# Making the last chunk's outputs as rows on top of the transposed accumulator, with the norms divided anew among the engines

### Which function is being tuned?

```python
# x: normalised tokens, g: gates of each image
h = relu(einsum('bsd,bfd->bsf', x, W1m) + b1m[:, None, :])
out = einsum('bsf,bdf->bsd', h, W2m) + b2m[:, None, :]
res = x + out
mu = res.mean(axis=-1, keepdims=True)
var = res.var(axis=-1, keepdims=True)
return (res - mu) * rsqrt(var + LN_EPS) * lng + lnb
# and the caller: h = h + _L0_ffn_ref(_layernorm(h), ...)
```

### What was edited?

In the last chunk TensorE no longer makes outputs with features on partitions. For each tile of tokens it transposes the accumulator of the chunks before into a PSUM bank (`start` with the first transpose, no `stop`) and adds to the same bank the three products of the hidden units (now the stationary operand) with 512 columns of the weights. So VectorE's last additions to `acc` go. Six banks serve four images in turn; images 2 and 3 wait until ScalarE has read the banks of images 0 and 1. VectorE takes the statistics of all four images from PSUM. Image 0 is normalised by ScalarE out of PSUM and multiplied and added by GpSimd. Images 1 and 2 are centred and multiplied by the gain in place in PSUM by VectorE, scaled by ScalarE and added by GpSimd; image 3 is done by VectorE alone. The epsilon comes in as the bias of the square root.

```diff
-        def turned_bank(b, t):
-            return (NT * b + t) % 2 if b < B - 2 else ((2, 3, 0), (4, 5, 6))[b - B + 2][t]
+        def rows_bank(b, t):
+            return ((0, 1, 4), (5, 6, 7))[b % 2][t]
...
-                        sp.wait_ge(*((y_ready, NT * b + t + 1) if b < B - 2 else (last_ready, NT * (b - B + 2) + t + 1)))
+                        sp.wait_ge(*((y_ready, NT * b + t + 1) if b < LATE else (last_ready, t + 1)))
...
-                def turn_rows(b):
-
-
-                    pe.wait_ge(added, 2 * (B * (CHUNKS - 1) + b) + 2)
-                    if b == 0:
-
-                        pe.wait_ge(low, first_unit(CHUNKS - 1) + units(CHUNKS - 1))
+                def output_rows(b):
+
+                    c = CHUNKS - 1
+                    pe.wait_ge(low, first_unit(c) + units(c))
+                    pe.wait_ge(pool_low, B * (c - 1) + b + 1)
+                    pe.wait_ge(hid_low, B * c + b + 1)
+
+                    pe.wait_ge(added, 2 * (B * (c - 1) + b) + 2)
+                    slot = (B * c + b) % HIDDEN_SLOTS
                     for t, (at, n) in enumerate(TILES):
-                        if turned_bank(b, t) < 2 and NT * b + t >= 2:
-
-                            pe.wait_ge(turned, min(NT * b + t, NT * (B - 2)) - 1)
+                        if b == 0 and t == 2:
+
+                            pe.wait_ge(added, 2 * (B * c - 1) + 1)
+                        if b == 1 and t == 0:
+                            pe.wait_ge(added, 2 * B * c)
+                        if b == 2:
+
+                            pe.wait_ge(scaled, t + 1)
+                        if b == 3:
+                            pe.wait_ge(scaled, NT + t + 1)
+                        bank = ps[0:n, rows_bank(b, t), :]
                         for dc in range(DC):
-                            m = pe.transpose(ps[0:n, turned_bank(b, t), dc * P:(dc + 1) * P],
-                                             acc[:, b, dc, at:at + n], ident[:])
-                        m.then_inc(accT_mm, 1)
+                            pe.matmul(ps[0:n, rows_bank(b, t), dc * P:(dc + 1) * P], acc[:, b, dc, at:at + n], ident[:],
+                                      start=(dc == 0), stop=False, is_transpose=True, skip_group_check=True)
+                        for k, (wk, hk) in enumerate(PARTS):
+                            m = pe.matmul(bank, hid[:, slot, hk, at:at + n], w2[c % 2][:, wk, b, :],
+                                          start=False, stop=(k == 2), skip_group_check=True)
+                        m.then_inc(rows_mm, 1)
...
-                        outputs(c, b)
-                        if not more and b:
-                            turn_rows(b - 1)
-                turn_rows(B - 1)
+                        if more:
+                            outputs(c, b)
+                        else:
+                            output_rows(b)
...
-                        act.wait_ge(ff2_mm, 2 * (turn - HIDDEN_SLOTS) + 2)
+                        before = turn - HIDDEN_SLOTS - B * (CHUNKS - 1)
+                        act.wait_ge(*((rows_mm, NT * before + NT) if before >= 0 else (ff2_mm, 2 * (turn - HIDDEN_SLOTS) + 2)))
...
-                def copy_rows(b):
+                def root_of_variance(b):
+                    act.wait_ge(moments_ready, b + 1)
+                    nc.scalar.activation(std[b][:], moments[b][:, :, 1], ACT.Sqrt, bias=epsilon[:]).then_inc(std_ready, 1)
+
+                def normalise_rows(b):
+                    act.wait_ge(rstd_ready, b + 1)
                     for t, (at, n) in enumerate(TILES):
-                        act.wait_ge(accT_mm, NT * b + t + 1)
-                        sums_out = {"accum_out": row_sums[b][0:n, t:t + 1]} if b < B - 2 else {}
-                        nc.scalar.activation(y[b][0:n, t, :], ps[0:n, turned_bank(b, t), :], ACT.Copy,
-                                             **sums_out).then_inc(turned, 1)
-
-
-                unused = [sums[t // 2][:, t % 2 * 2:t % 2 * 2 + 2].rearrange("p b d -> p (b d)") for t in range(NT)]
-
-                def square_rows(b):
-                    act.wait_ge(centred, b + 1)
-                    act.wait_ge(pool_low, B * (CHUNKS - 1))
-                    if b:
-                        act.wait_ge(squared_rows, NT * b)
+                        nc.scalar.activation(y[b][0:n, t, :], ps[0:n, rows_bank(b, t), :], ACT.Identity,
+                                             bias=shifts[0:n, t:t + 1], scale=rstd[b][0:n, t:t + 1]).then_inc(scaled, 1)
+
+                def scale_rows(b):
+                    act.wait_ge(rstd_ready, b + 1)
                     for t, (at, n) in enumerate(TILES):
-                        nc.scalar.activation(unused[t][0:n], y[b][0:n, t, :], ACT.Square,
-                                             bias=centres[b][0:n, t:t + 1],
-                                             accum_out=squares[b][0:n, t:t + 1]).then_inc(squared_rows, 1)
-
-                def normalise_rows(b):
-                    act.wait_ge(shifted, b + 1)
-                    for t, (at, n) in enumerate(TILES):
-                        nc.scalar.activation(y[b][0:n, t, :], y[b][0:n, t, :], ACT.Identity, bias=shifts[b][0:n, t:t + 1],
+                        act.wait_ge(gained, NT * (b - 1) + t + 1)
+                        nc.scalar.activation(y[b][0:n, t, :], ps[0:n, rows_bank(b, t), :], ACT.Copy,
                                              scale=rstd[b][0:n, t:t + 1]).then_inc(scaled, 1)
-
-                def root_of_variance(b):
-                    ready, done, count = (var_ready, std_ready, b + 1) if b < B - 2 else (late_var, late_std, b - B + 3)
-                    act.wait_ge(ready, count)
-                    nc.scalar.activation(std[b][:], var_eps[b][:], ACT.Sqrt).then_inc(done, 1)
 
                 made = 0
 
@@ -1368,16 +1366,12 @@
                             pool_high_part(*sum_of)
                         make_products(before + rest)
                         if not more and b == 1:
-                            copy_rows(0)
-                        if not more and b == 2:
-                            copy_rows(1)
-                square_rows(0)
-                root_of_variance(0)
-                normalise_rows(0)
-                square_rows(1)
+                            root_of_variance(0)
...
+                            normalise_rows(0)
+                root_of_variance(1)
+                scale_rows(1)
                 root_of_variance(2)
-                root_of_variance(1)
-                normalise_rows(1)
+                scale_rows(2)
                 root_of_variance(3)
...
                     pool.wait_ge(h2_ld[b], 16 * NT)
                     for t, (at, n) in enumerate(TILES):
                         pool.wait_ge(scaled, NT * b + t + 1)
                         if b == 0:
                             nc.gpsimd.tensor_tensor(y[b][0:n, t, :], y[b][0:n, t, :], norm_gain[0:n, :], ALU.mult).then_inc(multiplied, 1)
                             pool.wait_ge(multiplied, t + 1)
-                        else:
-                            pool.wait_ge(multiplied_late, t + 1)
                         nc.gpsimd.tensor_tensor(h2[b][0:n, t, :], h2[b][0:n, t, :], y[b][0:n, t, :],
...
-                def rows_of(b, t, n):
-                    return y[b][0:n, t, :] if b < B - 2 else ps[0:n, turned_bank(b, t), :]
-
-
-                def centre(b):
-                    dve.wait_ge(turned, NT * b + NT)
-                    dve.tensor_scalar(centres[b][:], row_sums[b][:], -1.0 / D, None, ALU.mult).then_inc(centred, 1)
-
-                def variance(b):
-                    dve.wait_ge(squared_rows, NT * b + NT)
-                    dve.tensor_scalar(var_eps[b][:], squares[b][:], 1.0 / D, LN_EPS, ALU.mult, ALU.add).then_inc(var_ready, 1)
+                def statistics(b):
+                    for t, (at, n) in enumerate(TILES):
+                        dve.wait_ge(rows_mm, NT * b + t + 1)
+                        mine.done(dve.bn_stats(stats[b][0:n, t, :], ps[0:n, rows_bank(b, t), :]))
+                    mine.settle()
+                    for t, (at, n) in enumerate(TILES):
+                        aggregate = dve.bn_aggr(moments[b][0:n, t, :], stats[b][0:n, t, :])
+                        if t < NT - 1:
+                            mine.done(aggregate)
+                        else:
+                            aggregate.then_inc(moments_ready, 1)
+                    mine.settle()
+                    dve.wait_ge(moments_ready, b + 1)
 
                 def shift(b):
+                    mine.done(dve.tensor_tensor(centres[:], zeros[:], moments[b][:, :, 0], ALU.subtract))
                     dve.wait_ge(std_ready, b + 1)
                     mine.done(dve.reciprocal(rstd[b][:], std[b][:]))
                     mine.settle()
-                    dve.tensor_tensor(shifts[b][:], centres[b][:], rstd[b][:], ALU.mult).then_inc(shifted, 1)
-
-                def statistics(b):
```

(89 more changed lines are left out.)

### Where does the old version spend its time?

How to read it: one execution, slowest core, us unless ns; L and a number is a source line. 1 busy time by engine, 2 the same in 40 slices (tenths; PEclk the granted TensorE clock), 3 DMA queues, 4 the chain that set the end, 5 groups by cost and what they waited for, 6 DMA issues and landing times.

```text
span 709.0 us, 13178 instructions; the slowest of 8 cores (703.3 to 709.0 us)
## 1 busy us (share of the span) xinstructions
PE 668.8 (94%) x4771; PEld 608.6 (86%) x4771; DVE 505.4 (71%) x927; ACT 449.3 (63%) x1069; POOL 342.5 (48%) x263
## 2 busy tenths in 40 slices
PE   8988999999999898999999999999999999999970
PEld 4767778887878776799999999999999999999970
DVE  3794774367357536164798889988898889988767
ACT  3446550873386273237678878787878878787561
POOL 2432201402020200227668787787878787877315
PEclk9998999999999799999999999999999999999995
DMA  9900004000200260198855776668655776585103
GB/s 229 277 2 1 1 1 138 1 1 24 81 0 1 86 214 0 37 276 257 238 170 180 229 241 170 198 196 266 191 192 179 245 235 172 192 236 154 58 7 126
DMA packets 25218, 97.54 MB, mean 138 GB/s; under 512 B 3250, under 2 KB 3378, under 8 KB 21826
## 3 DMA queue, kind: packets, MB, share of 16 engines
q1 hardware_dynamic: 25122, 96.67, 44.6%
q10 hardware_dynamic: 32, 0.03, 0.0%
HBM read 89.98 MB, written 6.72 MB: 136 GB/s over the span
## 4 chain that ended last, share of the span: by engine, by line
PE 52%; DVE 2%; DMA 2%; ACT 1%; issue 0%; DVEq 0%; SPq 0%
PE ps L1184 23%; PE ps L1197 14%; PE ps L1218 13%; DMA base<-shared_W 2%; PE ps L1245 1%; DVE out_stats L1506 1%; DVE tv_pool L1516 0%; DVE tv L1523 0%; PE ps L1234 0%; ACT sums L1312 0%; PE ps L1216 0%; DVE products L1530 0%; ACT tv_pool L1300 0%; DVE tv L1530 0%; PE ps L1239 0%
## 5 line engine op out<-in xcount | busy, mean ns | idle before, releaser
L1395 POOL TENSOR_TENSOR sums<-sums,products 128x512 f32<-128x512 f32 x210 | 273.6, 1329 | 100.7 <-ACT products L1339 67.3
L1339 ACT ACTIVATE products<-tv_pool,pool_gates 128x256 f32<-128x256 f32 x420 | 187.5, 505 | 3.3 <-DMA tv_pool<-tv_W_pool 3.0
L1184 PE MATMUL ps<-gates,tv 128*128 128x64 f32 x1536 | 181.9, 271 | 0.8 <-DVE w L1443 0.8
L1184 PEld LDWEIGHTS ps<-gates,tv 128*128 128x128 f32 x1536 | 180.9, 192 | 1.5 <-issue 1.0
L1271 ACT CAST w<-ps 128x512 fp32r<-128x512 f32 x98 | 57.5, 586 | 89.2 <-DVE ps L1438 86.8
L1218 PE MATMUL ps<-hid,w 128*128 128x274 f32 x768 | 112.8, 293 | 0.0
L1218 PEld LDWEIGHTS ps<-hid,w 128*128 128x128 f32 x768 | 102.3, 189 | 0.0
L1443 DVE TENSOR_TENSOR w<-ps,w 128x512 fp32r<-128x512 f32 x98 | 67.3, 687 | 24.4 <-ACT w L1271 23.6
L1461 DVE TENSOR_TENSOR acc<-ps,acc 128x546 f32<-128x546 f32 x120 | 83.3, 714 | 0.1
L329 POOL TENSOR_TENSOR h<-h,norm_bias 98x512 f32<-98x512 f32 (+1 forms) x12 | 15.1, 1284 | 137.3 <-DVE rows L809 137.3
L1438 DVE TENSOR_TENSOR ps<-ps,base 128x512 f32<-128x512 f32 x98 | 67.4, 688 | 6.1 <-PE ps L1184 6.0
(11 more groups left out here) (174 smaller groups left out, 949.9 us busy)
## 6 DMA issues: line engine op xcount, KB each, us to landing
tv<-tv_W SPq DMA_DIRECT2D x90, 512.0 KB, 7.9
tv_pool<-tv_W_pool SPq DMA_DIRECT2D x16, 1024.0 KB, 6.3
base<-shared_W SPq DMA_DIRECT2D x16, 512.0 KB, 7.4
x_scratch<-xT SPq DMA_DIRECT2D x2, 1096.0 KB, 6.3
x<-x_scratch SPq DMA_DIRECT2D x2, 1096.0 KB, 14.1
v<-w_qkv SPq DMA_DIRECT2D x2, 1024.0 KB, 17.9
tv<-tv_W SPq DMA_DIRECT2D x1, 2048.0 KB, 12.1
raw_patches<-x SPq DMA_DIRECT2D x3, 588.0 KB
```

The costliest lines, as they stand in the source:

```text
L1184: m = pe.matmul(in_bank(c, k)[:, :, n * STRIPE:(n + 1) * STRIPE], lhs, gates[:], start=True, stop=True)
L1339: nc.scalar.activation(products[:, n // 2 % PRODUCTS, k], tv_pool[tc % 2][:, e], ACT.Copy, scale=pool_gates[:, 2 * pair + k, e:e + 1]).the ...
L1395: nc.gpsimd.tensor_tensor(total, total, products[:, m % PRODUCTS], ALU.add).then_inc(pooled, 1)
```

### What were the times without the change?

| | |
|---|---|
| median of 3 runs | 711.76 us (710.88 to 713.41) |
| profiled execution's own time | 710.92 us |
| its span, slowest core (core 5) | 709.0 us (cores 703.3 to 709.0) |
| TensorE busy in the span | 668.8 us (94%) |
| VectorE, ScalarE, GpSimd busy | 505.4, 449.3, 342.5 us |
| granted TensorE clock, 677 to 685.3 us | 1.00 |
| 685.3 to 709 us | TensorE busy 2.85 us, VectorE 18.72, ScalarE 8.69, GpSimd 11.94 us |

### Faster or slower?

Faster: a run takes 1.2% less time than it did.

| | before | after |
|---|---|---|
| median | 711.32 us (710.26 to 713.41, 4 runs) | 702.88 us (702.38 to 703.72, 4 runs) |
| ratio | | 0.9879, 95% interval 0.9853 to 0.9904 |
| profiled execution, slowest core's span | 710.92, 709.0 us (core 5) | 703.13, 701.3 us (core 0) |

A forecast was written before the change was run, and what follows sets the result against it. VectorE's operations after the last low half were taken to bound the end: start at 684.9 us plus 13.3 us gives 698.2 instead of 705.4 us, so 711.8 - 7.2 = 704.6 us, range 702.6 to 707.4 us.

The forecast's parts named there:

- What bounds the end: Last 37 us: TensorE hardly pauses until about 682 us; from there VectorE's operations, one after another until 705.4 us, set the end.
- The later start: Last image's low half of hidden units: rows take TensorE 1.3 us a tile, 3.9 us an image; ready 2.9 us later, 684.9 us.
- The length of the chain: VectorE behind the last low half, never waiting: three gains, two statistics, one scaled addition, small operations; 13.3 us, ending at 698.2 us.
- What left it: Leaving VectorE's path: one image's 2.1 us scaled addition, a gain slowed to 3.3 us, last accumulator additions, image 1's statistics.
- The rival to slower: PSUM gains and statistics beside GpSimd slow, 3.3 not 2.1 us (three stages, 3.6 us), rows lag 4 us: 712.2 us; slower 0.03.
- GpSimd and the stores: At the kernel's end: GpSimd's three additions for image 2 end near 696.5 us; the store behind VectorE's last operation costs the same.

### Why was the prediction right?

The forecast was 704.6 us (702.6 to 707.4), faster; measured were 702.88 us, which is right in direction and near the lower end of the range. The mechanism holds; several of its sizes were off, as below. The main cause of the gain is that VectorE's chain of operations behind the last low half of the hidden units (the second part of their split, the last thing that the output matmuls wait for) became 10.5 us shorter, 12.96 us instead of 23.46, while it began 2.0 us later. That needs both parts of the change: with the outputs made in rows alone the kernel took 1.0031 times the time before, with the new division of the norms alone 0.9973, with both 0.9879.

- **What bounds the end.** The prediction had VectorE's operations from the last low half on as the end. It holds: leaving out the transposes, which gave that low half 2.1 us earlier, moved VectorE's last operation by 2.1 us; handing three operations of image 2 back to VectorE moved it by 1.8 us and the end of the span by 1.3 us. (The whole kernel came out 0.4% slower by the runs, with intervals that overlap a little, and 1.3 us slower by the mean span of its cores.)
- **The later start.** The prediction put 3.9 us of TensorE's time on an image of rows, and the low half 2.9 us later. It measured 3.4 us and 2.0 us. Both terms of a tile were taken from busy times and came out too high. Without the transposes nine matmuls of 512 columns held TensorE for 2.08 us, so three take 0.69 us and not 0.78, and the four transposes of a tile are the other 0.44 of its 1.13 us, not 0.5; the rest is the rounding of 1.28 to 1.3 us. Over two images this is 1.0 of the 1.3 us by which VectorE's last end was forecast too late (698.2 us, against 696.9 us on the same time axis).
- **The length of the chain.** Forecast 13.3 us without a wait (its terms as printed add up to 13.5 us, unrounded to 13.2), measured 12.96 us with 0.37 us idle: gain multiplications 2.04 to 2.07 us, statistics 1.86 to 1.88 and 0.31 us, scaled addition 2.06 us.
- **What left it.** As the prediction named them: the last additions to the accumulator (2.8 us), image 2's scaled addition (2.1 us), and a gain multiplication of 3.26 us that now takes 2.04. Two things it did not price: small operations on 128x3 elements, 2.8 us before and 0.5 us after, and 2.5 us of waits for ScalarE, 2.0 of them for its copies and squares, which VectorE's statistics from PSUM make needless, and 0.5 for its square roots. It did not have to, since it added up the chain after the change from its own start. One thing it named wrongly: the statistics of image 1 did not leave VectorE's chain, as ScalarE had made them before; what left with them is the wait and the small operations.
- **The rival to slower.** It feared multiplications in place in PSUM at the slow rate of 3.3 us for three. They ran at 2.04 to 2.07 us beside a busy GpSimd. The slow rate belongs to something else: with the same division and the rows of image 1 in SBUF the same instruction took 4.63 us for three, and with rows in PSUM 0.75 us each. So keeping the rows in PSUM is part of the gain and no risk to it; the prediction did not see that. It is 2.6 of the 5.8 us by which VectorE's end is earlier with rows in PSUM than with the same division and the outputs in their old form (there ScalarE copies images 0 and 1 to SBUF); the additions to the accumulator are 2.7, the statistics of image 1 and the shift of image 0, which there fall behind the low half, 2.6, and 2.0 us are paid back by the later start.
- **GpSimd and the stores.** The prediction had GpSimd's additions for image 2 end near 696.5 us on the time axis of the trace before, in time. Measured are 25.4 us from the start of the last chunk's first low half, which is 695.8 us on that axis, 1.0 us before VectorE. It also had the stores behind VectorE cost the same as before; the stretch behind VectorE is 0.4 us longer, which offset part of the 1.3 us above. GpSimd was in time only just: the stores go out in the order of the images, the span ends 4.0 us behind VectorE instead of 3.6, and so 8.55 us of VectorE's gain are 8.2 us at the end. When the transposes were left out and VectorE ended 2.1 us earlier still, only 1.1 us of it arrived; with image 2 taken off GpSimd too, 1.9 us of the 2.1 us did.

For the slow pairs of operations the Trainium skill has a rule, in "SBUF — State Buffer", section "Who interferes with whom": a VectorE instruction with two SBUF inputs contends with a GpSimd instruction that reads SBUF, and one with at most one SBUF input, outside the 2-port perf modes, does not. The traces agree: with both inputs in SBUF 1747 ns beside GpSimd and 737 ns with GpSimd idle, with one input in PSUM 746 ns beside GpSimd; GpSimd's own operations went from 1.27 to 1.71 us in the first case.

What stays open: the runs give the rows alone 0.5 to 3.9 us more than before where its profile shows 0.3 us more behind the last chunk's start. By the mean span of the eight cores over the counted runs it is 1.0 us (707.7 against 706.8 us). Whether something ahead of that point moved was not looked into. Nor was ScalarE's order changed in the kernel with the rows alone, so a better division short of the new one, with rows, was not tried. What each part of the new division is worth alone (image 0 out of PSUM, the statistics, image 1's gain) was added up from traces and not run.

### What carries over to other kernels?

When one engine's ordered chain is the end, first count that chain alone, from the event that starts it, operation by operation; a rearrangement of the work ahead of it pays only if the chain itself loses operations or waits. Here a new layout of the outputs cost 0.3% alone, and handing one image's work to an engine that was still busy cost 0.4% alone, but together with the rest they gave 1.2%: with the new layout the rows of the first images stood ready in PSUM while TensorE still worked, so that their statistics could be taken there, and GpSimd was done with image 1 in time for image 2. Where VectorE must run beside GpSimd, try leaving one of its tensor inputs in PSUM: here that made three operations take 2.04 us instead of 4.63.

### What did the runs show of the hardware?

- Beside a busy GpSimd, VectorE's operation on 98x512 and 77x512 elements with both tensor inputs in SBUF took up to 1.75 us instead of 0.74, and GpSimd's up to 1.76 instead of 1.27 us; those that overlapped only in part took less. With one input in PSUM, in place in the bank too, VectorE took 0.75 us and GpSimd 1.28 us.
- A tile of four fp32 transposes into quarters of a bank and three products of 512 columns added in the same bank took TensorE 1.12 to 1.15 us (98 and 77 rows alike), at a granted clock of 1.00. Without the transposes it took 0.69 us, so the four cost 0.44 us, 0.11 us each.
- Neither the busy time of a short group nor the distance to the start of the next is its price: four transposes showed 0.60 us busy, eight 1.03 us, and the first product started 0.36 us after the first of four, where leaving four out saved 0.44 us.
- The stores go out in order on one queue and held it for 0.4 us each where they did not wait (three of image 3 in 1.20 to 1.29 us); in the changed kernel the span went on for 5.0 us after GpSimd's last addition, of image 2, and with image 2 on VectorE, so that the queue was free, for 3.5 us after VectorE's last operation.
